# Three reorderings in a decoder layer: K's weight split, dealt-out statistics, and the first cross and FFN tiles

**Trace summary.** How to read it: one execution, slowest core, us unless ns; L and a number is a source line. 1 busy time by engine, 2 the same in 40 slices (tenths; PEclk the granted TensorE clock), 3 DMA queues, 4 the chain that set the end, 5 groups by cost and what they waited for, 6 DMA issues and landing times. The chain is left out here.

```text
span 1363.1 us, 19357 instructions
## 1 busy us (share of the span) xinstructions
PE 1323.4 (97%) x6330; PEld 1099.5 (81%) x6330; DVE 1097.3 (81%) x1782; ACT 819.0 (60%) x1555; POOL 635.5 (47%) x558
## 2 busy tenths in 40 slices
PE   6899999999999999999999989999999899999998
PEld 5677788887888878888887778888888778888886
DVE  6999999989999899999999766665555777777774
ACT  5866666666666666566566454444446366666664
POOL 4665344343443434434334553444445565555551
PEclk9999999999999999999999999999999999999999
DMA  9000101001001110010050464444443312222212
GB/s 340 21 12 21 62 32 40 24 31 62 11 20 62 31 62 0 31 62 0 26 200 1 160 237 145 150 141 142 167 152 118 126 37 93 92 92 92 93 62 93
DMA packets 54540, 113.92 MB, mean 84 GB/s; under 512 B 2769, under 2 KB 7121, under 8 KB 52561
## 3 DMA queue, kind: packets, MB, share of 16 engines
q1 hardware_dynamic: 54480, 113.22, 23.3%
HBM read 88.05 MB, written 25.17 MB: 83 GB/s over the span
## 5 line engine op out<-in xcount | busy, mean ns | idle before, releaser
L827 POOL TENSOR_TENSOR a_ss<-a_ss,a_eu 128x512 f32<-128x512 f32 x64 | 82.5, 1290 | 270.8 <-DVE a_ss L634 270.8
L494 ACT ACTIVATE k_or_row<-bank 128x512 f32<-128x512 f32 x192 | 115.1, 599 | 53.3 <-PE bank L82 49.3
L616 DVE SCALAR_TENSOR_TENSOR bank<-bank,k_or_row 128x510 f32<-128x510 f32 x192 | 132.5, 690 | 15.2 <-ACT k_or_row L494 10.0
L832 POOL TENSOR_TENSOR a_sv<-a_sv,a_euv 128x512 f32<-128x512 f32 x64 | 82.6, 1291 | 119.2 <-DVE a_sv L651 119.2
L514 ACT ACTIVATE bank<-bank,a_nbr 128x510 f32<-128x510 f32 x64 | 42.2, 660 | 119.2 <-DVE bank L616 119.2
L401 PE MATMUL bank<-a_wo_hi,a_y_hi 128*128 128x512 f32 x256 | 100.4, 392 | 0.0
L401 PE MATMUL bank<-a_wo_hi,a_y_lo 128*128 128x512 f32 x256 | 99.7, 389 | 0.0
L401 PE MATMUL bank<-a_wo_lo,a_y_hi 128*128 128x512 f32 x256 | 99.6, 389 | 0.0
L1543 POOL TENSOR_TENSOR b_cx_lo<-b_cx,b_cx_hi 128x512 fp32r<-128x512 f32 x32 | 40.6, 1297 | 114.0 <-ACT b_cx_hi L1220 114.0
L836 POOL TENSOR_TENSOR a_y_lo<-a_yy,a_y_hi 128x512 fp32r<-128x512 f32 x64 | 85.9, 1342 | 2.0 <-ACT a_y_hi L537 2.0
L634 DVE TENSOR_TENSOR_SCAN a_ss<-a_mask,a_ee 128x514 f32<-128x514 f32 x64 | 79.6, 1244 | 2.2
(11 more groups left out here) (246 smaller groups left out, 4723.5 us busy)
## 6 DMA issues: line engine op xcount, KB each, us to landing
xres<-in_x SPq DMA_DIRECT2D x8, 1024.0 KB, 5.3
x_after_attention<-xres SPq DMA_DIRECT2D x8, 1024.0 KB, 4.3
xin<-x_after_attention SPq DMA_DIRECT2D x8, 1024.0 KB, 5.6
b_ct<-in_ctx_t SPq DMA_DIRECT2D x8, 1024.0 KB, 6.1
b_cx<-in_ctx SPq DMA_DIRECT2D x8, 1024.0 KB, 7.9
xres<-x_after_attention SPq DMA_DIRECT2D x8, 1024.0 KB, 5.6
x_after_cross<-xres SPq DMA_DIRECT2D x8, 1024.0 KB, 4.4
xin<-x_after_cross SPq DMA_DIRECT2D x8, 1024.0 KB, 5.6
```

The costliest lines, as they stand in the source:

```text
L494: sc.activation(u3[:, :, 1:], ps[m][:, :, :], ACT.Copy, scale=MIX[m]).then_inc(left[m], 1)
L616: ve.scalar_tensor_tensor(out=ps[m][:, :, 0:T - 1], in0=ps[m][:, :, 1:T], scalar=1.0 - MIX[m], in1=u3[:, :, 0:T - 1], op0=ALU.mult, op1=AL ...
L827: gp.tensor_tensor(ss3[:, :, 0:T], ss3[:, :, 0:T], eu[:, :, :], ALU.add).then_inc(b_done, 1)
L832: gp.tensor_tensor(sv3[:, :, 0:T], sv3[:, :, 0:T], euv[:, :, :], ALU.add).then_inc(a_done, 1)
```

**Starting point.**

| | before |
|---|---|
| median of 3 runs | 1364.01 us (1363.24 to 1364.49) |
| profiled execution | 1365.01 us, its span 1363.1 us |
| PE / PEld busy | 1323.4 us (97%) / 1099.5 us (81%) |
| DVE busy | 1097.3 us (81%) |
| ACT busy | 819.0 us (60%) |
| POOL busy | 635.5 us (47%) |
| granted TensorE clock, mean | 0.996 |

**Task.**

```python
def _L0_attn_ref(x, Wr, br, Wk, bk, Wv, bv, Wo, bo, time_decay, U):
    R = (_time_interp(x, EPS_R) @ Wr.T + br).reshape(n, t, H, HS)      # K, V alike
    e = jnp.exp(jnp.clip(W + K, -20.0, 10.0))
    past_attention = jnp.cumsum(e * V, axis=1)
    past_energy = jnp.cumsum(e, axis=1)
    eu = jnp.exp(jnp.clip(U.reshape(1, 1, H, HS) + K, -20.0, 10.0))
    WKV = (shift(past_attention) + eu * V) / (shift(past_energy) + eu)
    return (jax.nn.sigmoid(R) * WKV).reshape(n, t, -1) @ Wo.T + bo
...
def _L0_xattn_ref(query, key, value, score_matrix, ...):
    scores = (jnp.einsum('bqd,bkd->bqk', Q, K) + score_matrix) / jnp.sqrt(D_HEAD)
    out = jnp.einsum('bqk,bkd->bqd', jax.nn.softmax(scores, axis=-1), V)
    return jnp.einsum('bnd,ed->bne', out, Wo) + bo
...
def _reference_tuple_inner(x, W_r, W_k, W_v, mu_r, mu_k):
    r = jax.nn.sigmoid(jnp.einsum('btc,dc->btd', xr, W_r))
    k_act = jnp.square(jax.nn.relu(jnp.einsum('btc,dc->btd', xk, W_k)))
    out = r * jnp.einsum('btc,dc->btd', k_act, W_v)
...
x = x + attn(_layernorm(x)); x = x + xattn(_layernorm(x), ctx, ctx, fside); x = x + ffn(_layernorm(x))
```

**Modification.** In attention, K's weight split gets a semaphore of its own, is made one chunk earlier on ScalarE and, from chunk 1 on, stands behind the mix of V on VectorE instead of behind `denominator`. The four statistics of the next tile, the four parts of the residual and the normalisation are spread over the first three chunks. In the first cross tile, statistics, scaling and the split of the context stand behind the splits of the probabilities and of query chunk 2. In the first FFN tile, the receptance products take four banks in place of two, and half of k's split stands ahead of the reciprocal root.

```diff
@@ attention, ScalarE
+                    if is_first(i) and c == 0:
+                        split_high(4 * AHEAD)
                     if is_first(i) and c < HC - AHEAD:
-                        for m in range(4):
+                        if c + AHEAD + 1 < HC:
+                            split_high(4 * (c + AHEAD + 1))
+                        for m in range(1, 4):
                             split_high(4 * (c + AHEAD) + m)
-                    if 1 <= c < 3 and ahead:
-                        normalise(i + 1, 2 * c - 2)
-                        normalise(i + 1, 2 * c - 1)
+                    if c == 2 and ahead:
+                        normalise(i + 1, 0)
+                        normalise(i + 1, 1)
...
+                    if c == 2 and ahead:
+                        normalise(i + 1, 2)
+                        normalise(i + 1, 3)
@@ attention, VectorE
+            def between(i, c):
+
+                if not is_last(i):
+                    if is_first(i) and 1 <= c < 3:
+                        statistics(1, 2 * c - 1)
+                    elif not is_first(i) and c < 2:
+                        statistics(i + 1, 2 * c)
+                    if c == 2:
+                        if is_first(i):
+                            dve.wait_ge(st_done, 2 * SUB)
+                        aggregate(i + 1)
+                if c == 2 and not is_first(i):
+                    residual(i - 1, (1,))
+
...
-                    if c == 1 and ahead:
+                    if c == 2 and ahead and not is_first(i):
                         dve.wait_ge(st_done, (i + 1) * SUB + SUB)
                     mix("k", g)
-                    if c == 1 and ahead:
-                        aggregate(i + 1)
+                    between(i, c)
                     if back:
                         quotient(g - 1)
                     decayed(g, c)
                     if back:
                         refine(g - 1)
+                    if c == 2 and not is_first(i):
+                        residual(i - 1, (2, 3))
                     mix("v", g)
+                    if is_first(i) and 1 <= c < HC - AHEAD:
+                        split_rest(4 * (c + AHEAD))
                     clip(g)
...
                     denominator(g)
-                    if is_first(i) and c < HC - AHEAD:
-                        split_rest(4 * (c + AHEAD))
-                    if c == 0 and ahead:
-                        for s in range(SUB):
-                            statistics(i + 1, s)
+                    if is_first(i) and c == 0:
+                        split_rest(4 * AHEAD)
+                    if c < 2 and ahead:
+                        statistics(i + 1, 2 * c if is_first(i) else 2 * c + 1)
                     if c == 1 and not is_first(i):
-                        residual(i - 1, range(SUB))
+                        residual(i - 1, (0,))
@@ attention, GpSimd
-                    if c == 1 and not is_last(i):
+                    if c == 2 and not is_last(i):
                         rstd_of(i + 1)
@@ cross, ScalarE, first tile
                     q_high(1, 0)
                     q_high(1, 1)
-                    for k in range(KC):
-                        context_high(1, k)
...
                 probs_high(i, 0)
                 probs_high(i, 1)
-                if ahead:
+                if is_first(i):
+                    q_high(1, 2)
+                    for k in range(KC):
+                        context_high(1, k)
+                    q_high(1, 3)
+                elif ahead:
                     normalise(i + 2, (0, 1))
...
                     pc_high(i, c)
+                    if is_first(i) and c == 1:
+                        normalise(2, range(SUB))
@@ cross, VectorE, first tile
                     q_rest(1, 0)
-                    statistics(2, (0, 1))
                     q_rest(1, 1)
-                    statistics(2, (2, 3))
-                    dve.wait_ge(st_done, 3 * SUB)
-                    aggregate()
...
                 probs_rest(i, 1)
-                if ahead:
+                if is_first(i):
+                    q_rest(1, 2)
+                    statistics(2)
+                    q_rest(1, 3)
+                    dve.wait_ge(st_done, 3 * SUB)
+                    aggregate()
+                elif ahead:
@@ cross, GpSimd
-                if not is_last(i):
+                if is_first(i):
+                    for k in range(KC):
+                        context_rest(1, k)
+                    rstd_of(2)
+                elif not is_last(i):
@@ FFN
+        def r_bank(i, s):
+
+            return s if is_first(i) else s % 2
...
+                if isinstance(i, int) and i == 1 and k < 2:
+                    pe.wait_ge(capped, 3 + k)
...
-                if s >= 2:
+                if is_first(i):
+                    pass
+                elif s >= 2:
                     wait(pe, capped, i * SUB + s - 1)
...
+                elif is_first(i):
+                    pe.wait_ge(capped, 1 + c)
                 else:
                     wait(pe, capped, i * SUB + 3 + c)
...
+            mixed_rest("k", 0, 0)
+            mixed_rest("k", 0, 1)
             rstd_of(1)
-            for k in range(KC):
-                mixed_rest("k", 0, k)
+            mixed_rest("k", 0, 2)
+            mixed_rest("k", 0, 3)
```

More of the change, by code:

```diff
@@ L268, in attention_pass @@
         wlo_done = {m: sem("wlo_done_" + m) for m in "kvro"}
+        wkhi_done = sem("wkhi_done")
         NCONST = 4
@@ L468, in split_high @@
                 wait_piece(act, n)
-                sc.activation(piece(n)[1], raw(n), ACT.Copy).then_inc(whi_done, 1)
+                sc.activation(piece(n)[1], raw(n), ACT.Copy).then_inc(whi_done if n % 4 else wkhi_done, 1)
             def normalise(i, s):
@@ L603, in split_rest @@
             def split_rest(n):
-                dve.wait_ge(whi_done, n + 1)
+                dve.wait_ge(wkhi_done, n // 4 + 1)
                 ve.tensor_tensor(piece(n)[2], raw(n), piece(n)[1].bitcast(F32),
@@ L819, in split_rest @@
             def split_rest(n):
-                pool.wait_ge(whi_done, n + 1)
+                pool.wait_ge(whi_done, n // 4 * 3 + n % 4)
                 gp.tensor_tensor(piece(n)[2], raw(n), piece(n)[1].bitcast(F32),
@@ L1691, in receptance @@
                     wait(pe, relu_done, (i - 1) * KC + 3 + s)
-                three(te, bank[s % 2][:, :],
+                three(te, bank[r_bank(i, s)][:, :],
                       [((cut(m_hi["r"], k, s), cut(m_lo["r"], k, s)), (w_hi["r"][:, k, :], w_lo["r"][:, k, :]))
@@ L1838, in cap @@
                 wait(dve, r_proj, i * SUB + s + 1)
-                ve.tensor_scalar(gate[:, s, :], bank[s % 2][:, :], -math.log(SIG_CAP), None,
+                ve.tensor_scalar(gate[:, s, :], bank[r_bank(i, s)][:, :], -math.log(SIG_CAP), None,
                                  ALU.max).then_inc(capped, 1)
```

**Outcome.** Change in run time: -0.32%.

The changed kernel took 1359.54 us (median of 8 runs, 1357.98 to 1366.23) beside 1363.59 us of the kernel before: 4.1 us off by the medians. The recorded ratio, which is not that of the medians, is 0.9968, 95% interval 0.9953 to 0.9984: about 4.4 us. Run again on another occasion it took 1358.45 us (median of 5) beside 1363.87 us (of 27), ratio 0.9961 (0.9948 to 0.9975). One execution of the experiment with the attention part alone ran in a slow state, 1901.28 us at a mean granted clock of 0.656, and is left out.

The account below looks back on a forecast made before the run. TensorE was taken to bound the kernel, busy 1323.4 of 1363.1 us, so only idle gaps could be won. Attention 1.0, cross 2.2 and FFN 2.1 sum to 5.3 us: 1364.0 to about 1358.7 us, range 1355.8 to 1362.2.

Parts of the forecast that it names:

- First attention tile: K's 2.76 us wait: about 1.85 us of statistics leave, 0.6 returns, most gain comes back at V; attention counts 1.0 us.
- Second attention tile: Its 1.14 us wait comes from statistics and residual only spread, so most gain comes back; included in attention's 1.0 us.
- K's split: In the first attention tile, K's split now lies ahead of the V path; no size of its own.
- the same in sum: First attention tile: VectorE is nearly always busy with unchanged total work, so most gain returns as V's wait; no separate size.
- Cross, forecast 2.2 us: First cross tile: the 2.35 us context product wait goes, the second product may wait about 1 us; 2.2 us net.
- FFN, forecast 2.1 us: First FFN tile: the 1.1 us cap wait goes, some tenths of k's split's 1.7 us stay; 2.1 us.
- The strongest other side: Seven later attention tiles: 1 us more TensorE wait each, 7 us outweighing 4.3 us, about 1366.8 us; slower 0.06.

**Why the prediction was right.**

The kernel got faster because TensorE, which is busy 97% of the span, is held up less where each pass begins. The three waits that the edits aimed at shrank: K's in the first attention tile from 2.76 to 1.18 us, that of the first context product from 2.35 us to none, those in the first FFN tile from 2.8 to 0.8 us. Between fixed events of two traced executions, attention became 1.5 us shorter, cross attention 2.8 us and the FFN 1.7 us; with one part made at a time they were 1.3, 2.8 and 1.7 us. The forecast was 5.3 us off, to 1358.7 us; measured were 4.1 us (1359.54 us) and, run again, 5.4 us (1358.45 us). The size is right in sum, in part by luck: by these sections attention and cross attention gave 0.5 and 0.6 us more than counted, the FFN 0.4 us less. The terms, 1.0, 2.2 and 2.1 us, are less so by these sections, in part because the traced kernel before had a low clock in cross attention. Among executions of high mean clock (0.998 and 0.999) the parts gave 1.0, 2.0 and 2.0 us, 4 to 7 executions each beside 11 of before.

- **First attention tile, forecast 1.0 us together with the second.** The step was that three statistics leave the place ahead of K and one returns, about 1.2 us less in all, and that most of this comes back as longer waits for V. K's wait fell by 1.6 us. V's waits in that tile rose from 3.1 us in all to 4.3 us with the attention part alone, where the clock fell as before, and to 6.0 us in the whole change, where it didn't. The first wait of the second tile comes 112.0 us after the first transposes before, 111.3 us with the attention part alone and 111.0 us with all. The step held: 0.8 to 1.1 us are kept.
- **Second attention tile: the step that failed.** The forecast was that here too most comes back, since statistics and residual are only spread and VectorE is nearly always busy. Three waits of 2.6 us in all became two of 1.8 us, so 0.8 us were won. The first of the three before was 1.14 us; these are the others:

```profile
137.61 0.50 PE L80 MATMUL bank<-a_xu_hi,a_wv_hi 128*128 128x512 f32 x1 [1.00 <-DVE a_ee L646]
149.31 0.50 PE L80 MATMUL bank<-a_xu_hi,a_wv_hi 128*128 128x512 f32 x1 [0.49 <-DVE a_ee L646]
```

  With K's split left where it was and only the dealing out made, it is the same. VectorE had idle time: in attention of the kernel before it waited for ScalarE's reciprocal 44 times, 25.8 us in all.

```profile
DVE a_sv L664 <- ACT bank L531: 25.8, 44, 0.8
```

  One of these waits stands in the first chunk of the second tile:

```profile
116.28 0.69 DVE L664 TENSOR_TENSOR a_sv<-bank,a_sv 128x512 f32<-128x512 f32 x1 [0.76 <-ACT bank L531]
```

  After the change a statistic stands in that place and the wait is 0.17 us:

```profile
113.91 0.69 DVE L689 BATCH_NORM_STATS2 stats<-xin 128x6 f32<-128x512 f32 x1
114.76 0.69 DVE L672 TENSOR_TENSOR a_sv<-bank,a_sv 128x512 f32<-128x512 f32 x1 [0.17 <-ACT bank L532]
```

  That accounts for 0.6 of the 0.8 us. About 0.3 us are lost again behind the second tile: from its last wait to the end of attention it is 587.5 to 587.7 us in four executions with the dealing out and 587.1 to 587.4 us in four without.
- **VectorE's work "the same in sum".** The instructions are the same, but their time is not: VectorE was busy 670.4 us in attention before and 665.0 us after, most of the difference in two clips of 0.4 us that at times lasted up to 1.5 us. With K's split moved alone it also fell, to 668.8 us, and nothing was gained, so this is not the cause.
- **K's split.** The forecast only said that it now lies ahead of V's path. Moved alone it won nothing: 1365.47 us beside 1364.26, and 723.9 us for attention beside 723.0 to 723.4, the second tile's first wait coming 0.7 us later than before. With only the dealing out, attention took 721.5 us. So the gain of attention is the dealing out.
- **Cross, forecast 2.2 us.** The step was that the wait of 2.35 us behind a scaling goes, that the second context product waits about 1 us, and that the first runs at an undisturbed pace. The mechanism was right: the wait is gone, the second context product waits 0.46 us, the transposes behind it 0.68 us. The pass was 345.4 us long with this part and 347.7 to 349.0 us without it. That is more than forecast because the clock was not counted: the stretch from 810 to 820 us was granted 0.83 in the execution before, a mean of TensorE's levels of 1.2 and 2.4 GHz, and 1.00 after. By the one execution that had the wait and no low clock behind it, about 1.5 us are the order and 1.0 us the clock. That execution is the shortest of those without this part, although its clock fell later, at the end of the pass (0.83 over 1050 to 1060 us).
- **FFN, forecast 2.1 us.** The waits fell from 2.8 to 0.8 us as expected: one went with the four banks, and of the wait for k's split some tenths stay. The first V product starts 21.8 us after ScalarE's first instruction of the pass before and 19.7 us after. By the first V product of the second tile 1.6 us of the 2.2 are left, and 1.7 us at the end. The forecast took the whole gain of the first tile as kept; which engine takes the last tenths back in the second was not tried.
- **The strongest other side** was 1 us more of waiting in each of the seven later attention tiles, since aggregate and residual now lie ahead of V's weighing (its terms, 1364.0 + 7 - 4.3, give 1366.7 us and not 1366.8). It did not come: all tiles behind the second lost about 0.3 us together, and the two waits that TensorE has there grew from 0.49 and 0.54 to 0.64 us each.

What stays open: the sections add to 6.0 us, the times to 4.1 and 5.4 us. Executions of the kernel before differ by their clock: those with a mean of 0.999 took 1363.5 us (median of 15), those with 0.995 took 1364.9 us (of 13), and the profiled one, at 0.996, took 1365.01 us. So the trace of before lies on the long side: at a mean clock of 0.998 and 0.999 the whole change is 5.2 us off on the second occasion. Why the first occasion gave 4.1 us is not shown.

**What to carry to other kernels.**

Where the busiest engine waits only at the beginnings of passes, list these waits with what released each and move foreign work out of that one chain. The gain was near the wait less the waits that followed it: 1.0 of 1.6 us in the first attention tile, about 1.5 of 2.35 us in cross attention. Work that is only spread is not free of effect: look for idle time of the engine that does it, since a statistic moved into VectorE's wait of 0.76 us cost TensorE nothing. And look at the clock behind a wait: behind the wait of 2.35 us in cross attention it fell in four of five executions, at a cost of about 1 us, while in attention, which VectorE paces, the low clock cost 0.2 us. To tell differences of 1 us, compare sections between fixed events, and times of equal mean clock.

**What the runs showed of the hardware.**

A VectorE subtraction lasted through seven GpSimd instructions. In the first profiled execution of the change, in the last cross tile, a subtraction with two inputs in SBUF lasted 8.79 us (0.68 us a little later, where GpSimd did nothing), and TensorE stood 4.86 us behind it:

```profile
1059.99 1.27 POOL L1581 TENSOR_TENSOR c_wr_lo<-c_raw_r,c_wr_hi 128x512 fp32r<-128x512 f32 x1
1060.44 8.79 DVE L1464 TENSOR_TENSOR c_mixed_r_lo<-c_mixed_r,c_mixed_r_hi 128x512 fp32r<-128x512 f32 x1
1061.23 1.28 POOL L1581 TENSOR_TENSOR c_wk_lo<-c_raw_k,c_wk_hi 128x512 fp32r<-128x512 f32 x1
1062.49 1.28 POOL L1581 TENSOR_TENSOR c_wv_lo<-c_raw_v,c_wv_hi 128x512 fp32r<-128x512 f32 x1
1063.73 4.94 POOL L1588 TENSOR_TENSOR xres<-xres,out_row 128x512 f32<-128x512 f32 x4
1069.88 0.79 PE L1166 MATMUL bank<-b_l_hi,b_pc_hi 128*128 128x512 f32 x1 [4.86 <-DVE b_pc_lo L1362]
```

It ends 0.6 us after the last of seven GpSimd instructions that stand without a gap. Behind TensorE's wait the stretch from 1070 to 1080 us was granted a clock of 0.77. In the second execution of the same kernel the same instruction took

```profile
1060.14 1.35 DVE L1464 TENSOR_TENSOR c_mixed_r_lo<-c_mixed_r,c_mixed_r_hi 128x512 fp32r<-128x512 f32 x1
```

and 1.32 to 1.38 us in the six others. In these seven it ends about 0.55 us after one GpSimd instruction that was already running, and the next GpSimd instruction takes 1.75 to 1.79 us in place of about 1.28. The Trainium skill, "SBUF — State Buffer", section "SBUF: two separate sides", says that a VectorE instruction with two SBUF inputs and a GpSimd instruction that reads SBUF exclude each other: the one that starts first has the shared pair of ports for its whole instruction. The traces agree for the seven, and go beyond it in the 8.79 us, which lasted over seven instructions. That GpSimd held it there too is read from the order of the ends and not tested; what decides between the two was not tried.

The clock does not follow from a wait alone: behind waits of 1.2 and 2.6 us that were equal within 0.02 us, the stretch from 40 to 50 us was granted 0.83 in one execution and 1.00 in another. It cost only 0.2 us there, where VectorE paces TensorE: TensorE was busy 1.9 us longer and idle 1.7 us less.
